# Another order of steps for four engines in the first mixture-of-experts layer, and two banks for its sparse half

**Trace summary.** How to read it: one execution, slowest core, us unless ns; L and a number is a source line. 1 busy time by engine, 2 the same in 40 slices (tenths; PEclk the granted TensorE clock), 3 DMA queues, 4 the chain that set the end, 5 groups by cost and what they waited for, 6 DMA issues and landing times.

```text
span 469.0 us, 9834 instructions
## 1 busy us (share of the span) xinstructions
PE 397.3 (85%) x3387; PEld 334.5 (71%) x3387; DVE 301.8 (64%) x899; ACT 254.1 (54%) x765; POOL 143.1 (31%) x236
## 2 busy tenths in 40 slices
PE   3757998709797887999999999999999898977797
PEld 1536887608666866888888888888888675657567
DVE  3364643701816343778788888888888886658664
ACT  2714465113143235777788777777777676760323
POOL 3452120160455130122442445454232225211100
PEclk9988999957989799899999999999999999998999
DMA  6932000010222220000000003600000000000003
GB/s 189 280 101 61 1 1 2 0 45 1 67 68 69 63 68 27 1 10 1 13 22 2 21 13 121 272 13 14 2 3 1 1 1 1 2 0 1 1 2 91
DMA packets 18080, 19.40 MB, mean 41 GB/s; under 512 B 2504, under 2 KB 15920, under 8 KB 17520
## 3 DMA queue, kind: packets, MB, share of 16 engines
q1 hardware_dynamic: 17008, 16.68, 11.7%
q0 software_dynamic: 1024, 2.10, 1.5%
HBM read 14.12 MB, written 4.65 MB: 40 GB/s over the span
## 4 chain that ended last, share of the span: by engine, by line
PE 63%; ACT 12%; DVE 11%; issue 8%; POOL 3%; SPq 1%; DMA 1%; DVEq 0%; ACTq 0%
PE ps L641 54%; ACT pb L1353 8%; PE ps L874 6%; POOL xd L498 2%; POOL rstd L476 1%; DVE qk L1883 1%; ACT xng L1249 1%; DVE qk L1799 1%; DVE stats L1485 1%; DVE xs L1675 1%; SPq L336 1%; DMA bv0r<-in_bv 1%; ACT hid L1332 1%; PE ps L747 1%; DVE qT L1799 1%
## 5 line engine op out<-in xcount | busy, mean ns | idle before, releaser
L1353 ACT ACTIVATE pb<-ps,nmax 128x128 f32<-128x128 f32 x256 | 78.7, 396 | 1.8 <-DVE nmax L1767 1.8
L476 POOL TENSOR_TENSOR rstd<-var,neghalf 128x4 f32<-128x4 f32 x25 | 25.6, 1026 | 154.4 <-DVE var L1490 154.4
L641 PE MATMUL ps<-w,hid 128*128 128x128 f32 (+1 forms) x348 | 50.0, 292 | 4.3 <-ACT hid L1332 3.5
L641 PEld LDWEIGHTS ps<-w,hid 128*128 128x128 f32 x348 | 46.1, 203 | 9.0 <-issue 7.5
L1767 DVE TENSOR_REDUCE nmax<-ps 128x4 f32<-128x512 f32 x64 | 41.2, 686 | 10.3 <-PE ps L641 10.3
L1675 DVE SCALAR_TENSOR_TENSOR xs<-ps,w,xs 128x128 f32<-128x128 f32 x64 | 18.0, 344 | 45.5 <-PE ps L641 45.4
L1790 DVE TENSOR_TENSOR pb<-pb,psums 128x512 f32<-128x512 f32 x64 | 45.1, 704 | 2.2
L1345 ACT COPY pb<-ps 128x512 f32<-128x512 f32 x48 | 26.8, 590 | 30.1 <-PE ps L874 30.1
L874 PE MATMUL ps<-ident,pb 128*128 128x128 f32 x256 | 36.1, 284 | 0.5 <-DVE pb L1790 0.5
L641 PE MATMUL ps<-pb,v 128*64 128x128 f32 x512 | 35.1, 279 | 1.4 <-DVE pb L1774 1.4
L641 PEld LDWEIGHTS ps<-pb,v 128*64 128x64 f32 x512 | 27.4, 137 | 7.2 <-issue 3.4
(11 more groups left out here) (299 smaller groups left out, 971.7 us busy)
## 6 DMA issues: line engine op xcount, KB each, us to landing
w<-in_W SPq DMA_DIRECT2D x2, 1024.0 KB, 9.0
ewis<-in_ewi SPq DMA_DIRECT2D x1, 2048.0 KB
ewos<-in_ewo SPq DMA_DIRECT2D x1, 2048.0 KB
xload<-xd SPq DMA_DIRECT2D x23, 64.0 KB, 1.9
yd<-hid SPq DMA_DIRECT2D x11, 128.0 KB, 1.8
xs<-in_x SPq DMA_DIRECT2D x4, 256.0 KB, 6.2
out_x<-xs SPq DMA_DIRECT2D x4, 256.0 KB, 2.9
ctx_all<-in_ctxT SPq DMA_DIRECT2D x4, 192.0 KB, 7.7
```

What stands on the lines that cost most here:

```text
L476: pool.tensor_tensor(rstd[:], var[:], neghalf[:], ALU.pow).then_inc(sem("ln_rstd"), 1)
L641: return pe.matmul(dst, lhsT, rhs, start=start, stop=stop)
L1353: last = act.activation(prob[2 * u + a][:, h, :], ps[2 + a][:, h, :], ACT.Exp, bias=nmax[2 * u + a][:, h:h + 1], accum_out=psums[2 * u + a ...
```

**Timings so far.**

| | us |
|---|---|
| time, median of 3 runs (469.47 to 473.19) | 471.96 |
| the profiled execution's own time | 470.74 |
| its span | 469.0 |

**Reference program.**

```python
x = x + L0_xattn(layernorm(x), ctx)      # one head; q, k, v projections, softmax, attend
x = x + L0_ffn(layernorm(x))             # see below
x = x + L1_xattn(layernorm(x), ctx)      # 16 heads
x = x + L1_ffn(layernorm(x))             # gate network, top 2 of 8, selu experts

def L0_ffn(x, Wg, W1, W2):               # W1 (8, 128, 256), W2 (8, 256, 128)
    probs = softmax(x @ Wg)
    topw, topi = top_k(probs, 2); topw = topw / sum(topw)
    combine = sum(one_hot(topi, 8) * topw[..., None], axis=1)
    h = relu(einsum('nd,edf->enf', x, W1))
    y = einsum('enf,efd->end', h, W2)
    return einsum('ne,end->nd', combine, y)
```

**Patch.** The lists of steps of PE, ACT, DVE and POOL in the dense half are rewritten. `hidden` and `relu` work on one half `f` of an expert's hidden layer at a time, with a semaphore count for each. The steps `a_project_k` and `a_project_qv` are split in two each. The moments for groups 2 and 3 are steps of their own, and on POOL every `power_act` stands ahead of both `scatter`s. In the sparse half, ACT does `relu_chunk(c + 1)` ahead of `copy_y(c)`; the transposed chunks alternate between banks 3 and 5, the results between 2 and 4, where each had one bank; and the three norms between chunks have their moments and their scaling two chunks apart.

```diff
+        def x_bank(c):
+            return ps[3 + 2 * (c % 2)][:, 0, :]
+        def y_bank(c):
+            return ps[2 + 2 * (c % 2)][:, 0, :]
...
 # POOL
             power(0)
             pre_bias(0)
             power(1)
+            power_act(2, 0)
...
-            power(2)
+            power(3)
             expert_constants()
-            power(3)
+            power(4)
+            pre_bias(2)
+            power_act(5, 1)
+            pre_bias(3)
             dispatch_constants()
             for i in range(2):
-                power_act(4 + i, i)
-                pre_bias(DENSE + i)
+                power_act(6 + i, i)
             for i in range(2):
-                power_act(6 + i, i)
                 scatter(DENSE + i)
...
 # PE
-            def hidden(E):
+            def hidden(E, f):
                 g, e = E // E8, E % E8
                 if e == 0:
                     pe.wait_ge(sem("B_xTl"), g + 1)
-                wait(pe, "B_relu", E)
-                for f in range(F0):
-                    mm_parts(ps[f], (w1h[:, e, f, :], w1l[:, e, f, :]), (xTh[:], xTl[:])).then_inc(sem("B_h"), 1)
+                wait(pe, "B_relu", F0 * (E - 1) + f + 1)
+                mm_parts(ps[f], (w1h[:, e, f, :], w1l[:, e, f, :]), (xTh[:], xTl[:])).then_inc(sem("B_h"), 1)
...
-            hidden(0)
-            steps = {0: a_project_k, 1: a_project_qv, 2: a_scores, 3: a_transpose, 4: a_attend, 6: b_transpose, 7: b_logits,
-                     9: b_rank}
...
+            hidden(0, 0)
+            hidden(0, 1)
+            a_k(2)
+            a_turn_x(2)
+            hidden(1, 0)
+            hidden(1, 1)
+            output(0)
+            hidden(2, 0)
+            hidden(2, 1)
+            output(1)
+            b_transpose(1)
...
+            hidden(9, 0)
+            hidden(9, 1)
+            a_attend(3)
+            output(8)
+            b_transpose(2)
+            hidden(10, 0)
+            b_logits(2)
+            hidden(10, 1)
+            output(9)
+            hidden(11, 0)
+            hidden(11, 1)
+            b_rank(2)
+            b_transpose(3)
+            output(10)
+            b_logits(3)
+            hidden(12, 0)
+            hidden(12, 1)
+            output(11)
+            hidden(13, 0)
+            b_rank(3)
...
 # ACT
-            b_exp(0)
-            for E in range(DENSE * E8):
-                relu(E)
-                if E == 0:
-                    a_scale(2)
...
+            a_scale(2)
+            relu(0, 0)
+            relu(0, 1)
+            relu(1, 0)
+            relu(1, 1)
+            b_exp(0)
...
-            for c in range(CH):
+            def relu_chunk(c):
                 act.wait_ge(sem("X_h"), c + 1)
                 wait(act, "X_y", c - 1)
                 act.activation(hTc[c % 2], ps[c % 2][:, 0:F0, :], ACT.Relu).then_inc(sem("X_relu"), 1)
+            def copy_y(c):
                 act.wait_ge(sem("X_y"), c + 1)
                 if c % 2 == 0:
                     wait(act, f"X_st{c // 2 % 2}", 16 * (c // 4))
-                act.copy(yc[c // 2 % 2][:, c % 2, :], ps[2][:, 0, :]).then_inc(sem("X_yout"), 1)
+                act.copy(yc[c // 2 % 2][:, c % 2, :], y_bank(c)).then_inc(sem("X_yout"), 1)
+            relu_chunk(0)
+            for c in range(CH):
+                if c + 1 < CH:
+                    relu_chunk(c + 1)
+                copy_y(c)
...
 # DVE
             a_max(0)
+            a_moments(2)
             a_max(1)
             a_add(0)
             b_norm(0)
             b_split_xT(0)
+            b_shift(0)
             a_add(1)
             b_norm(1)
-            b_shift(0)
+            a_moments(3)
             b_route_dense(0)
-            a_norm(2)
...
+            add_expert(8)
+            b_route(2)
+            b_slots(2)
+            add_expert(9)
+            b_shift(3)
+            b_route(3)
+            add_expert(10)
+            add_expert(11)
+            b_slots(3)
+            list_chunks()
+            add_expert(12)
+            add_expert(13)
+            add_expert(14)
+            add_expert(15)
+            list_returns()
...
-                if c in (2, 5, 18):
-                    c_norm({2: 0, 5: 1, 18: 2}[c])
+                if c in (2, 6, 18):
+                    moments([c_rows({2: 0, 6: 1, 18: 2}[c])], 2 * G + {2: 0, 6: 1, 18: 2}[c])
+                if c in (4, 8, 20):
+                    scale([c_rows({4: 0, 8: 1, 20: 2}[c])], "C_ln", 2 * G + {4: 0, 8: 1, 20: 2}[c])
```

More of the change, by code:

```diff
@@ L330, in build @@
         CONST2 = 11
-        CONST3 = 7
+        CONST3 = 6
         @block.sync
@@ L439, in _ @@
             pool.memset(var[:], 1.0).then_inc(sem("filled"), 1)
+            pool.memset(zero4[:], 0.0).then_inc(sem("filled"), 1)
             pool.memset(ones[:], 1.0).then_inc(sem("const"), 1)
@@ L481, in dispatch_constants @@
                 pool.memset(upto, 1.0).then_inc(sem("const3"), 1)
-                pool.memset(zero4[:], 0.0).then_inc(sem("const3"), 1)
                 pool.iota(region, pattern=[[P * REGION, E8]], base=0, channel_multiplier=0,
@@ L488, in dispatch_constants @@
                           allow_small_or_imprecise_dtypes=True).then_inc(sem("const3"), 1)
-                pool.wait_ge(sem("const3"), 6)
+                pool.wait_ge(sem("const3"), 5)
                 pool.affine_select(out=upto, in_=upto, compare_op=ALU.is_ge, fill=0.0, base=0,
@@ L528, in _ @@
             chain = Chain(pool, "pool")
-            pool.wait_ge(sem("filled"), 2)
+            pool.wait_ge(sem("filled"), 3)
             power(0)
@@ L652, in _, with a_turn_x @@
             pe.wait_ge(sem("const"), CONST)
-            def a_project_k(n):
-                x_bank, k_bank = banks_a(n)
+            def a_turn_x(n):
                 pe.wait_ge(sem("A_ln"), n + 1)
@@ L658, in a_project_k, with a_k, a_q, a_v @@
                 for t in range(GT):
-                    last = pe.transpose(x_bank[:, t, :], xng[n % 2][:, t, :], ident[:])
+                    last = pe.transpose(banks_a(n)[0][:, t, :], xng[n % 2][:, t, :], ident[:])
                 last.then_inc(sem("A_tr"), 1)
+            def a_k(n):
                 if n > 0:
                     pe.wait_ge(sem(f"x_in{n}"), 32)
-                mm(k_bank[:], wk0[:], ctx_all[:, GT * n:GT * (n + 1), :]).then_inc(sem("A_k"), 1)
-            def a_project_qv(n):
-                x_bank, v_bank = banks_a(n)
+                wait(pe, "B_xT", n - 1)
+                mm(banks_a(n)[1][:], wk0[:], ctx_all[:, GT * n:GT * (n + 1), :]).then_inc(sem("A_k"), 1)
+            def a_q(n):
                 pe.wait_ge(sem("A_xT"), n + 1)
-                mm(x_bank[:], wq0[:], xTA[n % 2][:]).then_inc(sem("A_q"), 1)
+                mm(banks_a(n)[0][:], wq0[:], xTA[n % 2][:]).then_inc(sem("A_q"), 1)
+            def a_v(n):
                 pe.wait_ge(sem("A_k_out"), n + 1)
                 for t in range(GT):
-                    last = mm(v_bank[:, t, :], ctx_all[:, GT * n + t, :], wv0[:])
+                    last = mm(banks_a(n)[1][:, t, :], ctx_all[:, GT * n + t, :], wv0[:])
                 last.then_inc(sem("A_v"), 1)
@@ L675, in a_scores @@
                 pe.wait_ge(sem("A_q_out"), n + 1)
+                pe.wait_ge(sem("A_k_out"), n + 1)
                 for t in range(GT):
@@ L726, in hidden @@
                     pe.wait_ge(sem("B_xTl"), g + 1)
-                wait(pe, "B_relu", E)
-                for f in range(F0):
-                    mm_parts(ps[f], (w1h[:, e, f, :], w1l[:, e, f, :]), (xTh[:], xTl[:])).then_inc(sem("B_h"), 1)
+                wait(pe, "B_relu", F0 * (E - 1) + f + 1)
+                mm_parts(ps[f], (w1h[:, e, f, :], w1l[:, e, f, :]), (xTh[:], xTl[:])).then_inc(sem("B_h"), 1)
             def output(E):
                 e = E % E8
-                pe.wait_ge(sem("B_relu"), E + 1)
+                pe.wait_ge(sem("B_relu"), F0 * (E + 1))
                 wait(pe, "B_y_out", E - 1)
@@ L745, in transpose_chunk @@
                     pe.wait_ge(sem("X_counted"), 1)
-                wait(pe, "X_xT", c)
-                pe.transpose(ps[3][:, 0, :], xload[c // 2 % NX][:, c % 2, :], ident[:]).then_inc(sem("X_tr"), 1)
+                if c == 1:
+                    pe.wait_ge(sem("C_v1_out"), 1)
+                wait(pe, "X_xT", c - 1)
+                pe.transpose(x_bank(c), xload[c // 2 % NX][:, c % 2, :], ident[:]).then_inc(sem("X_tr"), 1)
             def hidden_chunk(c):
@@ L766, in output_chunk @@
                 pe.wait_ge(sem("X_relu"), c + 1)
-                wait(pe, "X_yout", c)
+                if c == 1:
+                    pe.wait_ge(sem("C_v0_out"), 1)
+                wait(pe, "X_yout", c - 1)
                 for f in range(F0):
-                    last = mm(ps[2][:, 0, :], hTc[c % 2][:, f, :], w2[:, bass.ds(of_chunk[c], 1), f, :],
+                    last = mm(y_bank(c), hTc[c % 2][:, f, :], w2[:, bass.ds(of_chunk[c], 1), f, :],
                               start=f == 0, stop=f == F0 - 1)
@@ L793, in first_v @@
```

(203 more changed lines are left out.)

**Outcome.** Faster: a run takes 8.5% less time than it did.

The kernel takes 431.5 us (430.88 to 433.53, 4 runs) where the kernel before, in the same comparison, takes 472.5 us. The ratio is 0.915 (95% interval 0.910 to 0.920): 41 us less. The profiled execution of the changed kernel took 433.53 us, with a span of 431.8 us.

The account below looks back on a forecast made before the run. TensorE was taken as the dense half's limit (42.99 us busy in 45 us) except where it waits for a norm. The gains 14 + 3 + 5 + 2 + 10 = 34 us gave 438 us, range 429 to 449 us.

Parts of the forecast that it names:

- The hole and its clock: Dense half: powers ahead of both scatters remove about 14 us of TensorE's wait for group 3's norm; clock adds 3 us.
- The chunks: Sparse half's 23 chunks: relu first and two banks cut 1.44 to about 1.1 us each; 10 us with norm stalls.
- Early waits and the tail: Dense half: earlier relu and group 2's first norm save 5 us; the wait ahead of first projections loses about 2.
- Both steps come earlier: Dense half: the relu (3.6 us wait) and group 2's first norm (1.7 us) come earlier, 5 us with half clock.
- The rival: Two scatters in one piece delay chunk loads, VectorE waits for ranks: about 474 us; no chance of its own given.

**Why the prediction was right, and which terms were mis-sized.**

The kernel took 431.5 us where 438 us were predicted, with a range of 429 to 449 us. The direction and the main mechanism were right; several terms were too small, and one had the wrong sign in part.

**The main cause of the outcome** is TensorE's hole of 14.6 us in the dense half, with 14.0 to 16.6 of the 41 us; two further parts, the loop over the chunks and the rest of the new lists, are of similar size. POOL issued the eight indirect transfers of group 2 (about 10 us) ahead of a power of 1.06 us that TensorE's next transpose needed. VectorE had the input of that power ready at 89.8 us, before the first transfer was issued at 92.09 us:

```profile
89.65 0.17 DVE L1490 TENSOR_SCALAR var<-mv 128x4 f32<-128x4 f32 x1
```

With only that order changed, the kernel before went from 471.4 to 457.4 us; with only that order undone, the changed kernel went from 431.5 to 448.1 us, and a wait of 14.77 us stood again ahead of the same transpose. The Trainium skill, page "PSUM — Partial Sum Buffer", section "Engine vs sequencer instructions", says that the queues of ScalarE, VectorE and GpSimdE are strictly first in, first out. By that rule a ready step behind a long one has to wait, and the trace agrees: the power starts at 102.19 us, where the transfers end.

**The hole and its clock, put at 14 + 3 us:** right in size, 17 us against 16.6 us where the order alone was undone. With the old lists the edit alone brings 14.0 us, since a wait of 2.30 us for VectorE's late variance then takes its place.

**The chunks, put at 10 us:** the step from a new order and two banks to a shorter period held; the size did not. A chunk takes 1.00 us and not 1.1 us, since TensorE's own rows are then all that is left in the period. The two parts of the step need each other: in the changed kernel with one bank for the transposed chunks and one for the results a chunk took 1.26 us, and with the copy ahead of the relu again 1.44 us, as before. The change of the sparse half alone brought 11.9 us of time and 13.9 us in its own segment. What the forecast left out is that about 3 of those 13.9 us were clock: in the kernel before, the stretch 153.26 to 159.33 us of the chunks ran at a granted clock of 0.50, behind 4.3 us in which TensorE was busy for 1.5 us. With the powers alone moved, the old chunk loop ran at a clock of 1.00 and took 41.83 us in place of 45.19.

**Early waits and the tail, put at 5 + 2 us:** the early number came out by luck, and the tail lacked a term. Against a kernel with both other edits and the old lists (445.7 us), the new lists are worth 14.2 us; the parts in the two traces add up to 13.8. Early, the stretch from the first expert to group 1's first expert is 9.4 us shorter, where 5 were forecast, but the first expert starts 4.4 us later, for which the forecast had nothing: the two errors leave 5.0 us. At the tail, the wait ahead of the first projections fell from 3.49 to 1.33 us, the 2 us of the forecast, but the slow clock behind it had no term, and the 16 projections alone show 2.9 us of it (6.58 against 3.69 us). The remaining 3.7 us, ahead of that wait, are mostly a wait of 2.30 us for group 3's norm that the old lists leave, with slow work behind it (a granted clock of 0.71 over the next 5.9 us where the powers alone were moved); the forecast had counted this with the hole.

**"Both steps come earlier":** the relu and group 2's norm do stand earlier in the lists, but the first expert itself starts 5.0 us later, at 34.91 us in place of 29.91. In the other traces it started at 30.55 to 31.08 us with the old lists and at 33.67 to 35.05 us with the new ones, so the loss is clear and its size is 3 to 5 us. The chain of work that ended last in the changed kernel gives the reason:

```profile
7.58 11.76 DMA ctx_all<-in_ctxT
...
19.36 0.88 DVE stats L1578 x4
...
20.93 1.02 POOL rstdA L524
...
22.50 2.33 POOL w1l L546
...
26.05 2.37 POOL w1l L546
28.42 0.98 POOL rstd L485
```

Group 2's moments were put so early that they wait for a load, and POOL waits for them at the head of its list, 9.0 us where it had waited 6.9 us for ScalarE before. The weights' low halves behind it start at 22.45 us in place of 18.80, and the power of group 0's second norm at 28.30 us in place of 24.89. That makes some 3.4 of the 5.0 us; behind it the transposes and the gate's matmuls ran slower (1.12 and 1.87 us in place of 0.66 and 1.06). Whether another place for that one step avoids this was not tried.

**The rival** that two scatters in one piece would make the chunk loads late did not come true: the last indirect transfer was issued at 105.65 us, the first chunk load at 108.18 us, and the first transpose at 111.56 us followed the projections with no wait. VectorE waited 0.4 us for a rank, so the adds were not held up either. The forecast's price for this rival, 474 us, is 2 us above the kernel before, although a full loss of the gain would end at its 472 us.

**What to carry to other kernels.**

Look in each engine's list for a short step that another engine needs and that stands behind a long one nobody waits for; one such pair was worth 14 to 17 us here, and moving it is one line. Price a wait of TensorE together with the slow work behind it: behind a 3.5 us wait the same 16 matmuls took 1.7 to 3.4 us longer, in the four kernels that had that wait, and behind a 1.3 us wait no longer at all. Where one engine fills a bank and another empties it, the order of the emptying engine's steps and the second bank belong together: alone they gave 0.18 and 0.00 us of a chunk, together 0.44 us. And a step moved to the front of a list brings its own wait for data along.

**What the runs showed of the hardware.**

The 16 matmuls of the first projections ran at a granted clock of 0.54, and so mostly at the lower of the two levels (1.2 GHz), behind an idle time of 3.49 us in the kernel with the powers moved and the sparse half changed, and at 1.00 (2.4 GHz) behind one of 1.33 us in the changed kernel. Over all eight traces they took 5.38, 6.58, 6.80 and 7.07 us behind 3.48 to 3.50 us, and 3.69 us four times behind 1.33 to 1.34 us, so an equal wait does not cost an equal amount. In the kernel before, TensorE worked without a pause from 105.55 us, behind the 14.6 us hole, at a granted clock of 0.56 until 112.5 us and at 1.00 from there to 125 us. The Trainium skill, page "TensorE: Matmul & The Clock Gate", section "What's actually happening", says that the throttled state is the default and that activity releases it. The trace agrees: the low clock stands behind idle stretches and goes away under steady work.

A copy on VectorE was stretched while POOL subtracted. Copies of 128x256 took 0.29 us, but this one, on VectorE's timeline of the changed kernel, took 1.79 us:

```profile
124.39 1.79 DVE L1743 COPY w1c<-w 128x256 f32 x1 [0.26 <-PE ps L651]
126.10 0.28 DVE L1748 COPY xTc<-ps 128x128 f32<-128x128 f32 x1
```

and POOL's timeline has a subtraction there that ends just before it:

```profile
123.67 2.35 POOL L583 TENSOR_TENSOR wkl<-wk,wkh 96x1024 fp32r<-96x1024 f32 x1
```

The same pair shows in all eight traces. The copy took between 1.28 and 2.30 us, the longer the earlier it started within the subtraction, and ended 0.14 to 0.16 us after it each time. Not every step of GpSimd does this: a copy at 121.01 us took its usual 0.29 us inside a power of 128x4 (120.61 to 121.67 us). The Trainium skill, page "SBUF — State Buffer", section "Terms", describes a port pair that VectorE and GpSimd lock for a whole instruction, and the loser blocks. That fits the eight pairs, but no run here moved or removed the subtraction, so the cause is argued and not shown. TensorE waited 0.63 us behind the stretched copy in the changed kernel.

Code that nobody changed differed by up to 3 us between profiled executions (285.6 to 288.6 us behind the chunks). Over the 80 us that start 200 us into that code, the granted clock was 1.00 in the shortest of them and 0.95 to 0.96 in the two longest.
